# A recurrent graph kernel on one core: the tail tile's gather fetches 128 rows in place of 106

### What is the reference?

```python
h = relu(layernorm(x))                       # (6250, 128)
seq = h[dst].reshape(6250, 32, 128)
for t in range(32):                          # _lstm_last
    gates = seq[:, t] @ w_ih.T + hid @ w_hh.T + b_ih + b_hh
    i, f, g, o = split(gates, 4, axis=-1)
    c = sigmoid(f) * c + sigmoid(i) * tanh(g)
    hid = sigmoid(o) * tanh(c)
out = x + hid @ w_lin.T + b_lin
```

### What was edited?

The tail group's gather names all 128 partitions of `tail_rows` and of the index column, in place of the first 106. The indices of the other 22 are the padding, zero, so each of these fetches row 0 of the table. TensorE still reads rows 0 to 105 of `tail_rows` (`tail_rows[0:tail, s, :]`, line 497). Nothing else differs.

```diff
                         pool.indirect_dma_start(
-                            tail_rows[0:tail, s, :], None, table,
+                            tail_rows[:, s, :], None, table,
                             bass.IndirectOffsetOnAxis(
-                                ap=step_idx[0:tail, s, full_tiles:full_tiles + 1].bitcast(U32), axis=0),
+                                ap=step_idx[:, s, full_tiles:full_tiles + 1].bitcast(U32), axis=0),
                         ).then_inc(tail_landed[s], 16)
```

### Where does the old version spend its time?

How to read it: one execution, slowest core, us unless ns; L and a number is a source line. 1 busy time by engine, 2 the same in 40 slices (tenths; PEclk the granted TensorE clock), 3 DMA queues, 4 the chain that set the end, 5 groups by cost and what they waited for, 6 DMA issues and landing times.

```text
span 2054.3 us, 34463 instructions
## 1 busy us (share of the span) xinstructions
PE 1904.2 (93%) x11178; PEld 1540.9 (75%) x11178; DVE 1369.8 (67%) x2292; ACT 1456.1 (71%) x2547; POOL 1517.1 (74%) x1598
## 2 busy tenths in 40 slices
PE   8899999999999999999879999999999999999998
PEld 3478777777777777777667778777778777777777
DVE  8777666666666666666556666666666666666665
ACT  4667777777777777777667777777777777777764
POOL 4677777777777777777777777777777777777773
PEclk9999999999999999999989999999999999999999
DMA  7566767767766766667677776767777776676775
GB/s 262 195 207 211 211 210 211 210 211 211 210 211 210 212 209 211 211 210 212 203 213 205 208 203 201 210 204 207 204 202 209 203 204 206 204 207 204 200 211 169
DMA packets 165546, 426.88 MB, mean 208 GB/s; under 512 B 47497, under 2 KB 60126, under 8 KB 165514
## 3 DMA queue, kind: packets, MB, share of 16 engines
q0 software_dynamic: 136064, 405.08, 66.5%
q1 hardware_dynamic: 29300, 21.14, 3.3%
q10 hardware_dynamic: 150, 0.27, 0.0%
HBM read 410.28 MB, written 16.00 MB: 208 GB/s over the span
## 4 chain that ended last, share of the span: by engine, by line
POOL 58%; issue 20%; PE 12%; DMA 5%; DVE 4%; POOLq 1%; ACT 1%; SPq 0%; DVEq 0%; ACTq 0%
POOL rows L376 55%; PE ps L500 5%; DMA rows<-gate_table,step_idx 4%; POOL tail_rows L363 2%; PE ps L515 2%; PE ps L514 2%; PE ps L513 2%; DVE rows L731 1%; PE ps L568 1%; POOLq L373 0%; DVE h_lo L848 0%; DVE x_sb L787 0%; DVE moments L692 0%; DVE stats L685 0%; ACT cell L625 0%
## 5 line engine op out<-in xcount | busy, mean ns | idle before, releaser
L376 POOL DMA_INDIRECT rows<-gate_table,step_idx x1512 | 1432.4, 947 | 464.3 <-issue 448.7
L500 PEld LDWEIGHTS ps<-ident,rows 128*128 128x128 f32 x6024 | 689.9, 142 | 278.0 <-issue 151.7
L500 PE MATMUL ps<-ident,rows 128*128 128x128 f32 x6024 | 805.8, 277 | 98.9 <-DMA rows<-gate_table,step_idx 89.2
L617 ACT ACTIVATE ps<-ps,bias_cols 128x512 f32<-128x512 f32 (+1 forms) x1235 | 776.7, 634 | 122.5 <-PE ps L515 107.2
L513 PE MATMUL ps<-h_hi,w_hh_hi 128*128 128x512 f32 x1488 | 649.8, 437 | 0.0
L515 PE MATMUL ps<-h_hi,w_hh_lo 128*128 128x512 f32 x1488 | 589.6, 396 | 0.0
L514 PE MATMUL ps<-h_lo,w_hh_hi 128*128 128x512 f32 x1488 | 588.1, 395 | 0.0
L653 ACT ACTIVATE tanh_c<-cell 128x512 f32<-128x512 f32 x416 | 252.1, 606 | 392.6 <-DVE cell L829 384.4
L843 DVE TENSOR_TENSOR ps<-ps,tanh_c 128x512 f32<-128x512 f32 x372 | 260.3, 700 | 281.9 <-ACT tanh_c L653 281.9
L823 DVE TENSOR_TENSOR ps<-ps,cell 128x106 f32<-128x106 f32 (+1 forms) x403 | 268.5, 666 | 208.8 <-ACT ps L617 208.7
L515 PEld LDWEIGHTS ps<-h_hi,w_hh_lo 128*128 128x128 f32 x1488 | 280.4, 188 | 65.1
(11 more groups left out here) (56 smaller groups left out, 358.2 us busy)
## 6 DMA issues: line engine op xcount, KB each, us to landing
rows<-gate_table,step_idx POOLq DMA_INDIRECT x1512, 3.6
gate_table<-rows SPq DMA_DIRECT2D x48, 256.0 KB, 2.0
out<-x_sb SPq DMA_DIRECT2D x12, 256.0 KB
x_sb<-x SPq DMA_DIRECT2D x3, 768.0 KB, 8.5
step_idx<-steps SPq DMA_DIRECT2D x64, 24.5 KB
x_sb<-x SPq DMA_DIRECT2D x1, 512.0 KB, 5.6
tail_rows<-gate_table,step_idx POOLq DMA_INDIRECT x32
cell<-x,step_idx POOLq DMA_INDIRECT x24, 3.4
```

The costliest lines, as they stand in the source:

```text
L376: pool.indirect_dma_start(rows[:, slot, j, :], None, table, bass.IndirectOffsetOnAxis(ap=step_idx[:, s, g * TPG + j:g * TPG + j + 1].bitca ...
L500: last = nc.tensor.matmul(ps[:, base + q, j * P:j * P + m], src[:, q * hid:(q + 1) * hid], ident[0:m, 0:m], start=(j == 0), stop=first_ste ...
L617: return nc.scalar.activation(ps[:, 4 * (k % 2) + q, 0:width(b.group(k))], ps[:, 4 * (k % 2) + q, 0:width(b.group(k))], ACT.Sigmoid, bias= ...
```

### How long did it take before?

| | |
|---|---|
| time, median of 3 runs | 2056.0 us (2055.19 to 2057.07) |
| the profiled execution | 2056.6 us, its span 2054.3 us |
| mean granted TensorE clock | 0.989 of full speed |
| TensorE matmul / weight load busy | 1904.2 us (93%) / 1540.9 us (75%) |
| VectorE / ScalarE busy | 1369.8 us (67%) / 1456.1 us (71%) |
| GpSimd busy | 1517.1 us (74%) |
| software DMA queue (the gathers) | 136,064 packets, 405.08 MB, 66.5% of 16 engines' span |
| chain of work that ended last | GpSimd 58%, issue 20%, TensorE 12%, DMA 5%, VectorE 4% |

### Faster or slower?

Run time went down by 1.0%.

The changed kernel takes 2035.2 us (median of 4 runs, 2035.0 to 2035.5), the kernel before 2055.6 us in the same comparison (median of 4 runs, 2054.6 to 2057.1): 20.4 us less, a ratio of 0.990 with a 95% interval of 0.9885 to 0.9915.

The account below looks back on a forecast made before the run. The prediction took the issue of gathers on GpSimd as the bound; 2056.0 us less 19.7 us for 32 cheaper tail gathers, with nothing added for extra rows, made 2036.3 us. It predicted 2036.5 us, range 2033 to 2043.

Parts of the forecast that it names:

- GpSimd's issues as the bound: In the second batch, GpSimd issues gathers without a pause, so a step lasts as long as its issues, 31.89 us.
- 128 rows would cost what the neighbours cost: The tail gather on GpSimd, shaped like full ones, drops from 1563 to 947 ns, removing 616 ns each, 19.7 us.
- grow with rows: Slower outcome at the tail gather: its 1563 ns rise by 128/106 to 1.89 us, total 2066 us; chance of slower 0.05.
- 22 more rows a step cost nothing: On the DMA engines, 0.045 MB more beside 6.5 MB a step, 0.7% more traffic, no cost on the path.
- The sum: Whole kernel: 2056.0 us less 19.7 us for 32 tail gathers makes 2036.3 us.
- a late landing: Gathered rows arriving late, given with a lower granted clock as what lies above 2036.3 us; no size of its own.

### Why was the prediction right?

The change made the kernel 20.4 us faster (2055.6 to 2035.2 us), and the cause is shown: GpSimd's issue of the tail gather fell from 1563 to 946 ns in each of 32 steps, on an engine whose issues set the length of a step. By the packet counts 128 rows spread over 16 DMA engines where 106 went to two.

**GpSimd's issues as the bound: right.** The forecast read it from an interval between two tail gathers, 31.89 us, that was 24 times 1.25 us plus 1.86 us, while TensorE waited for the gathered rows. (The sum makes 31.86 us; the missing 0.03 us lie in the 24 full gathers.) After the change the interval is 31.25 us, 25 times 1.25. In neither kernel did GpSimd stand longer than 0.3 us between two gathers from 1030 to 2000 us, and the last gather is issued 20.2 us earlier. Two runs show it from either side. With the 106 rows kept and their gather only issued three groups earlier, the time did not change (ratio 1.0003), although TensorE's 20.9 us of waits for them were gone. With a second, superfluous gather of 128 rows in each step, 40.4 us were added where 32 issues of 1.25 us make 40.0.

**128 rows would cost what the neighbours cost: right, but only argued.** The forecast went by the shape: 128 indices of one column, as the full tiles' gathers have. It had no reason for the 1563 ns, and so had to leave the outcome open in which they would grow with rows (2066 us). The size was a guess from likeness, and a good one. The runs give the pattern. The gather took 929 ns with 112 rows, 987 with 120, 946 with 128, 1563 with 106 and 2552 with 127. By the packet counts the engines in use were 16, 15, 16, 2 and 1: the greatest number up to 16 that divides the rows. The duration goes with the rows on the fullest engine: 7 and 8 are cheap, 53 and 127 are not, and from 53 to 127 each adds 13.4 ns. It goes as well with the packets of a gather, which include tiny ones for the empty engines: 106 rows make 368 packets more than 128 rows do and 127 rows 960 more, and both come to 1.7 ns for each. The two always rise together in these runs, so which of them GpSimd pays for stays open. The Trainium skill has this rule in "DMA: Bandwidth & Descriptors", section "Why a DMA increments its semaphore by 16 and not by 1": the number of engines is the largest up to 16 that divides the slowest dimension of both sides, with 127 partitions on one. It names an exception for some direct copies issued by GpSimd, in which 127 partitions go to all 16. The packets of all five gathers, which are indirect, agree with the rule and not with the exception. Read before the forecast, it would have pointed to the right reason for the 1563 ns, but the rule gives engines, not the issue time.

**22 more rows a step cost nothing: right.** They are 1.4 MB in all, and the kernel with 112 rows, which fetches 16 fewer, takes 2036.1 us, no less. The software queue's share rose from 66.5% to 68.6%, but that isn't the rows: with a second gather of 128 rows in each step it was 65.9%.

**The sum: 19.7 us forecast, 20.4 us measured.** Two small terms show in the traces. A step shrank by 0.64 us and not 0.616, since the 24 full gathers took 0.03 us less in all (0.01 us of it the one right behind the tail's), and in all the last issue moved by 20.2 us. And the stretch behind the last issue shrank by 1.4 us (27.5 to 26.2 us). Together they are the 21.6 us between the two profiled executions; the 20.4 us are between medians, and the runs of the kernel before alone spread over 2.4 us, so this isn't resolved closer than to a microsecond or so.

The forecast allowed for a late landing above its sum. In these runs that has a price only behind the last issue. With the 106 rows issued 15 us before their turn the stretch there is still 27.7 us, so it isn't the tail's own rows that are awaited: a full tile's gather behind them landed 5.9 us after its issue in the kernel before, in place of 3.6 us. Why that one was so late, where those right behind a tail gather took some 4.1 to 5.2 us in other steps, is open. With 127 rows, which need 14.7 us to land, such a gather took 10.9 us and the stretch is 34.2 us, of which about 1.6 us are a lower granted clock of TensorE (0.84 from 2060 to 2070 us). Even there GpSimd never stood longer than 0.3 us between gathers.

The waits on the tail's rows were the tempting misreading. The tail gather landed 8.0 us after its issue with 106 rows (measured where it was issued early) and 3.6 us with 128, and TensorE's 20.9 us of waits for it in 25 steps, 0.84 us a step, would by themselves make 27 us in 32 steps. They were a symptom: time left over in a step that GpSimd had set.

### What carries over to other kernels?

Before an indirect gather is cut to the rows in use, look at how its row count divides: here counts with a divisor of 15 or 16 were cheap (112, 120, 128), a prime (127) and twice a prime (106) were dear, and padding to 128 cost nothing, with padded indices that are valid. Counts that go to 3 to 14 engines were not tried. Where an interval in the steady state equals the sum of one engine's issues to a part in a thousand, and its gaps never grow, that engine is the bound, and the names in another engine's waits don't matter: change the issues, not their order. Compare like instructions in a profile by size; a smaller one that takes longer marks a path worth understanding.

### What did the runs show that was not expected?

- Engines that get no rows still get packets, by the counts: 27 tiny ones each on 14 engines with 106 rows, 64 each on 15 with 127, 4 on the one empty engine with 120. Packets under 512 B that fall when rows are added were the mark of this.
- Landing follows the fullest engine as well: 3.4 us (7 rows), 3.6 (8 on 16 engines), 3.7 (8 on 15), 8.0 (53), 14.7 (127). Full tiles suffer too: their longest landing was 4.6 us beside 128 rows, 5.9 beside 106 and 11.3 beside 127.
- 8 rows on 15 engines took 987 ns, on 16 engines 946 ns. Why is open.
